# Opening and closing of the feed-forward stage in another order, with some first loads issued by GpSimd

## What was changed

The constants and the second half of the first group's context rows are issued by GpSimd, which had no part in this stage. ScalarE makes the high parts of Wo and of all four slices of W1 first, and waits for the constants afterwards; VectorE makes two low parts before the first divide, one before the low part of the transposed context, and two behind it. In the first group's first norm and in the last group's second norm, each half of 128 rows has its statistics and its norm before the other half begins, and the last group's halves are stored by a DMA each.

```diff
--- before.py
+++ after.py
@@ -1052,6 +1052,7 @@
         wo_ps = ps("wo_ps", [P, 2, D])
         w2_ps = ps("w2_ps", [P, 2, D])
         hid_ps = ps("hid_ps", [P, 2, BANK])
+        first_in = sem("first_in")
         c_in, cx_in, x_in, stored = sem("c_in"), sem("cx_in"), sem("x_in"), sem("stored")
         high_done, rest_done = sem("high_done"), sem("rest_done")
         tr_done = sem("tr_done")
@@ -1103,7 +1104,7 @@
             def load_cx(g):
                 if not first(g):
                     wait_alone(sp, passed, (cn_done, g))
-                for t in range(TF):
+                for t in range(1 if first(g) else TF):
                     for n in range(2):
                         row = sp.value_load(it_last[0:1, bass.ds(g * (2 * TF) + (2 * t + n), 1)], min_val=0, max_val=(IMAX - 1) * P)
                         sp.dma_start(cx[n * QT:(n + 1) * QT, t, :, :, :].rearrange("q j c v -> q j (c v)"),
@@ -1120,9 +1121,6 @@
 
             load_cx(0)
             load_x(0)
-            sp.dma_start(ident[:, :], ident_in).then_inc(c_in, 16)
-            sp.dma_start(bv[:, :], b_v).then_inc(c_in, 16)
-            sp.dma_start(b1[:, :], b_1).then_inc(c_in, 16)
 
             def step(g, b):
                 load_cx(g + 1)
@@ -1133,8 +1131,22 @@
             step(0, 0)
             each_group(sp, step)
             store(NF - 2, 0)
-            store(NF - 1, 1)
-            sp.wait_ge(stored, 16 * NF)
+            for t in range(TF):
+                wait_alone(sp, passed, (ob_done, (NF - 1) * TF + t + 1))
+                sp.dma_start(out[(NF - 1) * RF + t * P:(NF - 1) * RF + (t + 1) * P, :], h1[1][:, t, :]).then_inc(stored, 16)
+            sp.wait_ge(stored, 16 * (NF - 1 + TF))
+
+        @block.gpsimd
+        def _(pool):
+            pool.dma_start(ident[:, :], ident_in).then_inc(c_in, 16)
+            for n in range(2):
+                row = pool.value_load(it_last[0:1, 2 + n:3 + n], min_val=0, max_val=(IMAX - 1) * P)
+                pool.dma_start(cx[n * QT:(n + 1) * QT, 1, :, :, :].rearrange("q j c v -> q j (c v)"),
+                               ctx_items[bass.ds(row, P), :].rearrange("(j q) f -> q j f", q=QT)).then_inc(first_in, 16)
+            pool.dma_start(bv[:, :], b_v).then_inc(c_in, 16)
+            pool.dma_start(b1[:, :], b_1).then_inc(c_in, 16)
+            pool.wait_ge(first_in, 16 * 2)
+            pool.wait_ge(c_in, 16 * 3)
 
         @block.tensor
         def _(pe):
@@ -1235,8 +1247,6 @@
 
         @block.scalar
         def _(act):
-            act.wait_ge(c_in, 16 * 3)
-            act.wait_ge(eps_set, 2)
 
             def split(i):
                 n, s = SLICES[i]
@@ -1288,10 +1298,11 @@
                         for t in range(TF):
                             root(g + 1, 0, t)
 
-            split(0)
+            for i in range(ready(1)):
+                split(i)
+            act.wait_ge(c_in, 16 * 3)
+            act.wait_ge(eps_set, 2)
             transposed(0, 0)
-            for i in range(1, ready(1)):
-                split(i)
             for t in range(TF):
                 root(0, 0, t)
             step(0)
@@ -1304,7 +1315,6 @@
         def _(dve):
             dve.memset(eps[:, :], EPS).then_inc(eps_set, 1)
             dve.memset(zero[:, :], 0.0).then_inc(eps_set, 1)
-            dve.wait_ge(c_in, 16 * 3)
             CH = 3
 
             def split(i):
@@ -1317,7 +1327,10 @@
             def divide(g, b):
 
                 cn = h1[b]
-                dve.wait_ge(cx_in, (g + 1) * (2 * TF * 16))
+
+                dve.wait_ge(cx_in, (g + 1) * (2 * TF * 16) - 2 * 16)
+                if first(g):
+                    dve.wait_ge(first_in, 2 * 16)
                 for j in range(2):
                     dve.reciprocal(rl[:, :, :, j * HB:(j + 1) * HB], cx[:, :, :, j * HB:(j + 1) * HB, DK - j * DK]).then_inc(rl_done, 1)
                 dve.wait_ge(rl_done, g * 2 + 2)
@@ -1412,21 +1425,25 @@
                             dve.wait_ge(tr_done, tr_at(g + 1, 1))
                         norm(g + 1, 0, n - NORM - 1, 1 - b)
 
+
             split(0)
+            split(1)
             divide(0, 0)
+            split(2)
+            dve.wait_ge(c_in, 16 * 3)
             transposed(0, 0)
-            for i in range(1, ready(1)):
-                split(i)
-            attn_stats(0, 0)
+            split(3)
+            split(4)
+            dve.wait_ge(x_in, 16)
             dve.wait_ge(tr_done, tr_at(0, 1))
             for t in range(TF):
+                stats(0, 0, t, 0)
                 norm(0, 0, t, 0)
             step(0, 0)
             each_group(dve, step)
             step(NF - 1, 1)
             for t in range(TF):
                 stats(NF - 1, 1, t, 1)
-            for t in range(TF):
                 norm(NF - 1, 1, t, 1)
 
 def layer(nc, a):
```

## What the kernel has to compute

```python
n = h.shape[0]                                   # 4096 rows, 512 columns, 8 heads, all float32
mask = adj.astype(jnp.float32) + jnp.eye(n)
q, k, v = (h @ Wq.T + bq), (h @ Wk.T + bk), (h @ Wv.T + bv)   # split in heads of 64
scores = jnp.where(mask == 0, -1e9, einsum('hnd,mhd->hnm', q, k) / sqrt(64))
ctx = einsum('hnm,mhd->nhd', softmax(scores), v).reshape(n, 512)
h1 = layer_norm(h + ctx @ Wo.T + bo, ln1_g, ln1_b)
ff = relu(h1 @ W1.T + b1) @ W2.T + b2            # 2048 hidden columns
return layer_norm(h1 + ff, ln2_g, ln2_b)
```

## The kernel as it stood

| | |
|---|---|
| time, median of 3 runs | 2035.13 us (2032.29 to 2037.93) |
| the profiled execution | 2035.24 us, span 2033.5 us |
| TensorE busy | 1897.5 us, 93% |
| VectorE busy | 1298.8 us, 64% |
| ScalarE busy | 957.1 us, 47% |
| GpSimd busy | 468.9 us, 23% |
| first instruction of the feed-forward on VectorE | 1144.53 us |

### Profiler output for the unedited kernel

The page is one execution under the profiler, slowest core; times in us unless marked ns, Lnnn a source line. Parts: engine busy times, 40 slices in busy tenths (PEclk is TensorE's granted clock), DMA queues, the critical chain, the costliest instruction groups (busy, mean ns, idle before and its releaser), DMA issues. The chain is left out here.

```text
span 2033.5 us, 53808 instructions
## 1 busy us (share of the span) xinstructions
PE 1897.5 (93%) x17562; PEld 1579.4 (78%) x17562; DVE 1298.8 (64%) x3153; ACT 957.1 (47%) x2209; POOL 468.9 (23%) x582
## 2 busy tenths in 40 slices
PE   5999994599999999999999579999999999999997
PEld 4777763377777777777777468888888888888886
DVE  6998856367777777777777555555555555555453
ACT  3222223377777877778777533333323232332222
POOL 0244240344444444444444200000000000000000
PEclk9999997699999999999999789999999999999999
DMA  9999946798887898877776201100000000000000
GB/s 369 389 400 387 364 133 241 258 321 265 276 268 238 254 287 264 253 241 235 238 213 196 59 22 32 32 32 31 31 28 28 27 30 31 30 22 31 31 10 21
DMA packets 178258, 336.57 MB, mean 166 GB/s; under 512 B 52979, under 2 KB 115827, under 8 KB 169504
## 3 DMA queue, kind: packets, MB, share of 16 engines
q0 software_dynamic: 50272, 145.94, 22.6%
q1 hardware_dynamic: 104656, 148.79, 21.2%
q10 hardware_dynamic: 23280, 41.21, 5.7%
HBM read 327.67 MB, written 60.10 MB: 191 GB/s over the span
## 5 line engine op out<-in xcount | busy, mean ns | idle before, releaser
L789 POOL DMA_INDIRECT kv<-kv_tab,att_rec x334 | 339.0, 1015 | 329.8 <-PE att_o_ps L884 135.6
L1192 PE MATMUL ff_hid_ps<-ff_hT,ff_high 128*128 128x256 f32 x2048 | 371.5, 283 | 1.7 <-DVE ff_hT L1341 1.7
L1270 ACT ACTIVATE it_tile<-ff_hid_ps,ff_b 128x256 f32<-128x256 f32 x256 | 107.4, 471 | 477.2 <-PE ff_hid_ps L1192 477.2
L1192 PEld LDWEIGHTS ff_hid_ps<-ff_hT,ff_high 128*128 128x128 f32 x2048 | 321.2, 189 | 9.5 <-DVE ff_hT L1341 2.1
L1208 PE MATMUL ff_w_ps<-ff_high,ff_hid 128*128 128x512 f32 x1024 | 323.1, 396 | 0.0
L912 ACT ACTIVATE att_kT<-att_tr_ps 128x512 f32<-128x512 f32 x330 | 200.6, 608 | 192.4 <-PE att_tr_ps L837 192.4
L1192 PE MATMUL ff_hid_ps<-ff_hT,rest_w1T 128*128 128x256 f32 x1024 | 288.5, 282 | 0.0
L1389 DVE TENSOR_TENSOR ff_hid<-it_tile,ff_hid 128x512 fp32r<-128x512 f32 x128 | 88.5, 692 | 287.1 <-ACT ff_hid L1273 281.8
L837 PE MATMUL att_tr_ps<-att_ident,kv 128*128 128x128 f32 x1320 | 218.1, 289 | 56.5 <-DMA kv<-kv_tab,att_rec 53.2
L925 ACT ACTIVATE att_s<-att_s_ps,att_negm 128x256 f32<-128x256 f32 x652 | 259.0, 508 | 0.0
L989 DVE TENSOR_REDUCE att_gmax<-att_s_ps 128x4 f32<-128x1024 f32 x164 | 200.6, 1223 | 70.9 <-ACT att_s L925 48.3
(11 more groups left out here) (200 smaller groups left out, 2582.2 us busy)
## 6 DMA issues: line engine op xcount, KB each, us to landing
qkv_adj<-in_adj_tab SPq DMA_DIRECT2D x64, 1024.0 KB, 9.6
att_qT<-q_tab SPq DMA_DIRECT2D x165, 128.0 KB
ctx_items<-att_orun SPq DMA_DIRECT2D x162, 130.0 KB
kv_tab<-qkv_kv ACTq DMA_DIRECT2D x7, 2056.0 KB, 26.5
ff_cx<-ctx_items SPq DMA_DIRECT2D x64, 130.0 KB, 2.7
qkv_x<-in_xT ACTq DMA_DIRECT2D x8, 1024.0 KB, 15.4
q_tab<-qkv_q ACTq DMA_DIRECT2D x8, 1024.0 KB, 28.3
it_reset<-in_x SPq DMA_DIRECT2D x16, 512.0 KB, 3.4
```

The lines of the kernel that those rows point to most:

```text
L789: return pool.indirect_dma_start(out=out, out_offset=None, in_=src, in_offset=bass.IndirectOffsetOnAxis(ap=index.bitcast(U32), axis=0), ** ...
L1192: mm = pe.matmul(hid_ps[:, n % 2, j * RF:(j + 1) * RF], part(1, k)[:, i, f * P:(f + 1) * P], hT[l][:, i, :], start=(i, l, k) == todo[0], s ...
L1270: ins = act.activation(raw[n % 2][:, cols], hid_ps[:, n % 2, cols], ACT.Relu, bias=b1[:, f:f + 1])
```

## On the chip

The kernel now needs 0.72% less time.

The changed kernel takes 2021.29 us in the median of five runs (2018.16 to 2023.06), the kernel before 2035.43 us in five (2032.29 to 2037.93): ratio 0.9928, 95% interval 0.9912 to 0.9943. The profiled execution took 2023.06 us with a span of 2021.4 us, so it is the slowest of the five.

A forecast was written before the change was run, and what follows sets the result against it. The prediction took the feed-forward's opening, a chain with TensorE mostly idle, to delay the kernel, and TensorE to set the pace afterwards. Its sum was 2035.1 - 10 (opening) + 0.3 (end), about 2025.4 us, range 2021.5 to 2029.5.

The forecast's parts named there:

- The opening shortens by about 10 us: Start of the feed-forward: transposes for the hidden rows, at 1183.12 before, start at 1173.2; about 10 us off.
- VectorE's four remaining W1 parts: Feed-forward's opening: VectorE makes these parts, 8.90 us, before it touches the first norm; hidden-row transposes start only at 1183.12.
- The stretch from there to the transposes: First norm to hidden-row transposes: statistics and norm 9.1 us, plus about 0.8 us for two waits for the root.
- five loads by SyncE: Feed-forward's opening: ScalarE idles 15.05 us until the last of five loads, issued in a row by SyncE, has landed.
- The loads through GpSimd: Feed-forward's opening: GpSimd issues ident, two context loads and two vectors; its earlier 64 KB load landed after 6.1 us.
- Norming one half after the other costs something: Root waits add about 0.8 us in the opening; at the end, less 0.5 us for the smaller store, about 0.3 us.
- The sum: Whole kernel: 2035.1 - 10 + 0.3, about 2025.4 us.
- Up to about 1144.5 us nothing changes: Stages ahead of the feed-forward: claimed to stay as they were until about 1144.5 us.
- whatever is taken off this opening comes off the whole: Behind the opening, from the hidden-row transposes on, TensorE sets the pace, so the opening's gain of about 10 us carries through.
- The way to the other side: Opening: GpSimd's loads take some 22 us, transposes start near 1167, gain lost, about 2037 us; slower given 0.03.

## Review

### Why the prediction had the cause right and the gain too small

**The cause.** The change is faster because VectorE no longer stands idle while the first group's constants and context rows are loaded. "Opening" is the time from VectorE's first instruction of the feed-forward to the transposes for the hidden rows. In it VectorE has 23 us of work in every kernel that was profiled (22.9 to 23.2 us): the kernel before, the change twice, and five kernels with a part of the change each. Before, it stood idle for 15.6 of 38.6 us, 11.7 of them in one piece; after, for 5.0 of 28.2 us. With the new order of the splits and waits alone, all loads by SyncE and the norms as before, the opening was 27.6 us and the kernel's time 0.9954 of that before (0.9936 to 0.9971).

**The opening shortens by about 10 us: held.** It was 10.4 us in the first profile of the change and 11.6 us in the second. The step that VectorE's four remaining W1 parts, standing ahead of the first norm, hold up the opening held too: with ScalarE's five high parts moved under the loads and VectorE left as it was, the opening was 35.7 us, only 2.9 us shorter. That the first profile came so near is in part luck, as two steps were off in opposite ways. Counted from the start of the stage, the prediction had the context there after 8.5 us and VectorE at the norm after 18.8; it was there after 7.6 us, and VectorE at the norm after 17.6. The stretch from there to the transposes was put at 9.9 us and took 10.6, 0.50 of them a wait for the product with Wo that the prediction did not have. (The prediction counts five loads by SyncE ahead of ScalarE's start; it issued eight, four of them for the context. No term of the sum rests on that number.)

**The loads through GpSimd: priced too slow, and hardly needed.** The prediction took 6.1 us to landing from a 64 KB load that GpSimd issues at the start of the whole kernel, where the DMA engines' busy share is 0.99 over the first 100 us. In the feed-forward its 64 KB load landed after 2.2 us and the 130 KB context loads after 3.8 us. It mattered little: with these loads put back to SyncE the opening was 28.7 instead of 28.2 or 27.0 us, and with GpSimd's loads alone, in the old order, it was 37.0 us. The Trainium skill, page "DMA: Bandwidth & Descriptors", section on the anatomy of one DMA from GpSimd, gives about 2.0 us and the bytes at 436 GB/s, an estimate of 2.15 us for 64 KB and 2.3 us for 130 KB. The trace agrees for the first (2.2 us); the context loads took 1 to 1.5 us longer, and the 8 KB vector behind them 4.7 us, so there the measurement decides.

**Norming one half after the other costs something: held.** The prediction put 0.8 us on the two waits for ScalarE's root in the opening and 0.3 us on the end (from VectorE's first addition of the last product to the end of the span). With both halves normed together again, the stretch from VectorE's first addition of the first norm to the transposes was 9.9 us instead of 10.6 and 10.4, and the end 11.66 instead of 11.87 us. A wait of 0.36 us for the root stands ahead of each half's reciprocal, and VectorE has nothing else to do meanwhile.

**What failed: the size, by two terms put at nothing.** The sum took 10 us off and put 0.3 us on, which made 2025.4 us and a range down to 2021.5 us; 2021.29 us were measured, 14.1 us less than before where the sum has 9.7. The 4.4 us between come from these terms:
- "Up to about 1144.5 us nothing changes", and the range set around the median of three runs as if that were known to a microsecond: about 3.1 us, the largest part. The stages ahead of the feed-forward have the same instructions in all eight profiles, yet the feed-forward opened anywhere from 1143.4 to 1151.4 us, and the kernel before took 2030.8 to 2048.5 us in 30 runs. A second series of the same change gave 2025.64 against 2038.00 us, 12.4 us less, and in its trace the feed-forward was 12.3 us shorter. So 11 to 12.3 us are seen in the traces where the change works. The rest up to 14.1 us fits the spread of the earlier stages, and the first series' own interval (11.6 to 17.9 us less) takes in 12.3. What makes those stages differ from run to run stays open; no single wait was found to carry it.
- That "whatever is taken off this opening comes off the whole", with the steady part behind it at nothing: that part, from the first hidden matmul to the last product, became 0.8 us shorter. In the first hidden block the granted clock was at its half level for some 3.3 instead of 5 us. Why is not shown. TensorE had stood idle for 6.7 instead of 11.2 us ahead of that block, but the idle time alone does not order the runs: with GpSimd's loads alone it was 11.8 us and with the loads put back to SyncE 6.5 us, and in both the half level lasted some 4.1 us.
- The opening gained 0.4 us more than its term in one profile, and 1.6 us more in another; the end was 0.1 us better than its term.

**The way to the other side** (GpSimd's loads landing after some 22 us) didn't come: none of them took longer than 4.7 us.

### What to carry to other kernels

Where a stage begins with loads, list for each engine what it could do without them, and put that ahead of its first wait; then look at the engine whose busy time in the stretch is nearest to the stretch's length, for, as long as its work stays the same, its idle time is all there is to win. Here that was VectorE, busy 23 of 38.6 us. Moving the work of the engine ahead of it (ScalarE, 2.9 us alone) does little until the binding engine's own order follows (11 us with both). For a change of half a per cent in a kernel whose other stages vary by as much, read the stage's own length in the trace, and set a range by the spread of the whole.

### What the runs showed of the hardware that was not expected

- The attention stage, with the same instructions, began within 1.6 us in the eight profiles (359.9 to 361.5 us, VectorE's first instruction) and ended up to 8 us apart (the feed-forward opened at 1143.4 to 1151.4 us), while the steady part of the feed-forward, 834.1 to 835.1 us, repeated within 1 us.
- On GpSimd's queue a 64 KB load landed after 2.1 to 2.2 us, but the 2 KB and 8 KB vectors issued behind the two context loads took 4.0 to 4.7 us; on SyncE's queue the same vectors, last of eight loads, took 2.4 to 2.9 us.
- At the start of the first hidden block TensorE's clock was granted at its half level for 3.0 to 5 us, and the idle time ahead of it did not order these: some 4.1 us both after 6.5 us of idle time (the loads put back to SyncE) and after 11.8 us (GpSimd's loads alone), 3.0 us after 6.7 us in the second profile of the change.
